# q split in bf16 halves before it is turned, and turned by DMA transposes in place of TensorE

**Trace summary.** How to read it: one execution, slowest core, us unless ns; L and a number is a source line. 1 busy time by engine, 2 the same in 40 slices (tenths; PEclk the granted TensorE clock), 3 DMA queues, 4 the chain that set the end, 5 groups by cost and what they waited for, 6 DMA issues and landing times.

```text
span 2940.8 us, 49799 instructions; the slowest of 8 cores (2928.3 to 2940.8 us)
## 1 busy us (share of the span) xinstructions
PE 2891.7 (98%) x18008; PEld 1699.2 (58%) x18008; DVE 2107.6 (72%) x2665; ACT 902.5 (31%) x1531; POOL 497.5 (17%) x442
## 2 busy tenths in 40 slices
PE   8999999999999999999999999999999999999998
PEld 3444444444454444456888888888854444444443
DVE  7867698889877777765766666665567767676773
ACT  4444200113343343245444334433311111111112
POOL 0001133331121111121111111111121212121210
PEclk9999999999999999999999999999999999999999
DMA  6577633364343333336445434442643333333331
GB/s 193 181 231 226 205 111 119 112 198 135 94 136 94 101 114 105 91 112 218 147 152 164 157 135 142 157 150 102 221 165 114 144 116 143 124 134 123 135 129 43
DMA packets 176367, 417.17 MB, mean 142 GB/s; under 512 B 13488, under 2 KB 95424, under 8 KB 166144
## 3 DMA queue, kind: packets, MB, share of 16 engines
q1 hardware_dynamic: 135936, 266.38, 28.3%
q0 software_dynamic: 40192, 147.61, 14.4%
HBM read 270.29 MB, written 143.66 MB: 141 GB/s over the span
## 4 chain that ended last, share of the span: by engine, by line
PE 89%; DVE 4%; DMA 3%; issue 2%; ACT 1%; DVEq 0%; SPq 0%; ACTq 0%; POOL 0%; POOLq 0%
PE p L1057 13%; PE p L1059 13%; PE p L1102 13%; PE p L1103 13%; PE p L830 7%; PE p L833 7%; PE p L832 7%; PE p L999 2%; PE p L1004 2%; PE p L1003 2%; PE p L1000 2%; PE p L1001 2%; PE p L1002 2%; DMA gsl<-w2r 1%; DMA gsl<-w1r 1%
## 5 line engine op out<-in xcount | busy, mean ns | idle before, releaser
L1057 PE MATMUL p<-boph,w1s 128*128 128x256 bf16 x3584 | 782.9, 273 | 0.7 <-DVE st L2081 0.5
L1059 PE MATMUL p<-bopl,w1s 128*128 128x256 f16 x3584 | 782.9, 273 | 0.0
L1057 PEld LDWEIGHTS p<-boph,w1s 128*128 128x128 fp8e4 x3584 | 350.7, 98 | 42.7 <-issue 1.9
L1059 PEld LDWEIGHTS p<-bopl,w1s 128*128 128x128 fp8e4 x3584 | 350.6, 98 | 40.5
L1102 PE MATMUL p<-w2b,fS 128*128 128x512 fp8e4 x768 | 292.7, 381 | 4.1 <-DVE rb L2232 4.1
L1103 PE MATMUL p<-w2b,lS 128*128 128x512 fp8e4 x768 | 292.6, 381 | 0.0
L1102 PE MATMUL p<-w2b,fA 128*128 128x512 fp8e4 x512 | 194.0, 379 | 0.0
L1103 PE MATMUL p<-w2b,lA 128*128 128x512 fp8e4 x512 | 194.0, 379 | 0.0
L2088 DVE TENSOR_TENSOR lA<-fA 128x2048 f16<-128x2048 f32 x48 | 139.8, 2912 | 63.0 <-DMA fA<-hd 63.0
L2088 DVE TENSOR_TENSOR lS<-fS 128x2048 f16<-128x2048 f32 x64 | 169.5, 2649 | 5.1 <-DVE fS L2102 0.5
L833 PE MATMUL p<-wqT_,xlo 128*128 128x512 bf16 x448 | 170.1, 380 | 0.0
(11 more groups left out here) (332 smaller groups left out, 5811.9 us busy)
## 6 DMA issues: line engine op xcount, KB each, us to landing
hd<-st POOLq DMA_DIRECT2D x128, 512.0 KB, 5.8
fA<-hd SPq DMA_DIRECT2D x64, 1024.0 KB, 6.8
gsl<-w1r SPq DMA_DIRECT2D x32, 512.0 KB, 4.9
gsl<-w2r SPq DMA_DIRECT2D x32, 512.0 KB, 5.3
wsl<-w1r SPq DMA_DIRECT2D x32, 512.0 KB, 3.9
xt<-xtm SPq DMA_DIRECT2D x32, 512.0 KB, 3.6
x1bd<-x POOLq DMA_DIRECT2D x32, 512.0 KB, 3.0
x1td<-x1T POOLq DMA_DIRECT2D x32, 512.0 KB, 4.3
```

The source lines that it names most:

```text
L1057: e.matmul(bank[:, 0:256], w1s[:, j, i, c, :], boph[g % 2][:, i, c, :], start=(not adds and c == 0), stop=False, skip_group_check=adds)
L1059: last = e.matmul(bank[:, 0:256], w1s[:, j, i, c, :], bopl[g % 2][:, i, c, :], start=False, stop=(c == 3), skip_group_check=adds)
```

**Old kernel.**

- time, median of 3 runs: 2942.4 us
- profiled execution: 2942.53 us
- its span, slowest core: 2940.8 us
- TensorE (PE) busy: 2891.7 us, 98%
- VectorE (DVE) busy: 2107.6 us, 72%
- ScalarE (ACT) busy: 902.5 us, 31%
- GpSimd (POOL) busy: 497.5 us, 17%
- chain of waits: share of PE, DVE, DMA: 89%, 4%, 3%
- DMA queue of SyncE (SP): share of the DMA engines' time: 28.3%

**Computes.**

```python
# x: (16, 2048, 1024); 16 heads of 64; weights 1024x1024; feed-forward 4096
q, k, v = x @ Wq.T + bq, x @ Wk.T + bk, x @ Wv.T + bv    # split in heads
q_kern, k_kern = exp(q - max(q)), exp(k - max(k))          # max over a head
kv    = einsum('bhsd,bhse->bhde', k_kern, v)
denom = einsum('bhqd,bhd->bhq', q_kern, sum_s(k_kern)) + 1e-6
y     = einsum('bhqd,bhde->bhqe', q_kern, kv) / denom
x1    = layernorm(x + y @ Wo.T + bo)
h     = relu(x1 @ quantize(W1).T + b1)     # quantize: -1, 0, 1
out   = layernorm(x1 + h @ quantize(W2).T + b2)
```

**Change tried.** After the normalisation ScalarE writes the bf16 high part of q with tokens still on partitions (q_hi), VectorE subtracts it for the low part (q_lo), and SyncE issues two DMA transposes a tile, one for each part, straight into qTh and qTl (turn_q). The parts lie in the memory of qb, in unit 0 elsewhere, so that the next unit's additions into qb wait for the transposes to land. The transposes on TensorE, their PSUM banks and the reads of them are gone. The order on ScalarE and VectorE around the first M is new, and the second kv is turned at unit 4 instead of 2. The semaphores d_qt are those of an earlier load, which leaves them at QT0. The diff, without the other semaphores' names and with short context:

```diff
@@ -38,6 +38,7 @@
 NSLAB = 64
+QT0 = 16 * NSLAB // 2
@@ -295,7 +296,22 @@
-    qprod = stack(AT_WV + 8192 * 3 + 16384 + 12288, AT_X, [("qprod", [128, D], F32)])["qprod"]
+    at_qb = AT_WV + 8192
+    at_qprod = AT_WV + 8192 * 3 + 16384 + 12288
+    qprod = stack(at_qprod, AT_X, [("qprod", [128, D], F32)])["qprod"]
+    m = stack(at_qprod, AT_X, [("qh00", [128, D], BF16), ("ql00", [128, D], BF16)])
+    qh_first, ql_first = [m["qh00"]], [m["ql00"]]
+    m = stack(at_qb, AT_X, [("qh0", [128, D], BF16), ("ql0", [128, D], BF16),
+                            ("qh1", [128, D], BF16), ("ql1", [128, D], BF16)])
+    qh, ql = two(m, "qh"), two(m, "ql")
+    m = stack(AT_RA + 36864, SB_END, [("qh01", [128, D], BF16), ("ql01", [128, D], BF16)])
+    qh_first.append(m["qh01"])
+    ql_first.append(m["ql01"])
+    def q_parts(n, r):
+        return (qh[r], ql[r]) if n else (qh_first[r], ql_first[r])
     m = stack(AT_RA, SB_END, [("bq_r", [128, D], F32), ("ksrep", [128, D], F32),
...
@@ -518,10 +535,6 @@
     def token_tile(n, r):
         return 2 * n + 1 - r
-    def q_banks(n, r):
-        return PB[2 * r:2 * r + 2] if n == NM - 1 or (n == 0 and r == 0) else PB[4 + 2 * r:6 + 2 * r]
     def tiles(u):
@@ -594,6 +607,16 @@
             e.dma_start(out=xt[r][:], in_=xtm[t // NT, t % NT, :, :]).then_inc(d_xt[r], 16)
+        def turn_q(n, r):
+            hi, lo = q_parts(n, r)
+            if n:
+                e.wait_ge(t_o, 2 * (n - 1) + r + 1)
+            e.wait_ge(s_qh, 2 * n + r + 1)
+            e.dma_start_transpose(out=qTh[r][:], in_=hi[:]).then_inc(d_qt[r], 16)
+            e.wait_ge(v_ql, 2 * n + r + 1)
+            e.dma_start_transpose(out=qTl[r][:], in_=lo[:]).then_inc(d_qt[r], 16)
         def load_ksrep(si):
@@ -719,16 +742,22 @@
                 load_quarters(0)
+            if n == 1:
+                turn_q(0, 0)
+                turn_q(0, 1)
             if n:
+                turn_q(n, 0)
                 load_xt(n, 0)
+                turn_q(n, 1)
                 load_xt(n, 1)
...
                 load_ksrep(1)
-            if n == 4:
+            if n == 6:
                 load_wo(1, range(4))
-        e.wait_ge(t_qtr, 4 * NM)
+        for r in range(2):
+            e.wait_ge(d_qt[r], QT0 + 32 * NM)
         for j in range(4):
@@ -875,7 +904,7 @@
         def q_product(n, i):
...
                 e.wait_ge(d_wkq[i], 32)
-            if n == 3 and i in (2, 3):
+            if n == 5 and i in (2, 3):
                 e.wait_ge(v_kvt, 4)
@@ -925,7 +954,7 @@
             else:
-                e.wait_ge(v_qe, 18)
+                e.wait_ge(v_qe, 30)
             for rr in range(2):
@@ -950,38 +979,15 @@
                     e.wait_ge(d_wvq[pr - 4], 32 if pr == 4 else 48)
-                if k == 14 and si == 0:
-                    q_transposed(0, 0)
                 bank = mbank[k % 4]
...
-        def q_transposed(n, r):
-            e.wait_ge(v_qn, 2 * n + r + 1)
-            if n == 0 and r == 0:
-                e.wait_ge(v_qe, 11)
-            elif n == 0:
-                e.wait_ge(v_ml, 16)
-            elif n == NS:
-                e.wait_ge(v_ml, 24)
-            elif n == NM - 1:
-                e.wait_ge(v_qe, 6 * NM)
-            else:
-                e.wait_ge(v_o, 4 * (n - 1) + 2 * r + 2)
-            banks = q_banks(n, r)
-            for rr in range(2):
-                for k in range(4):
-                    c = 4 * rr + k
-                    last = e.transpose(banks[rr][:, k * 128:(k + 1) * 128],
-                                       qs[r][:, c * 128:(c + 1) * 128], ident[:])
-                last.then_inc(t_qtr, 1)
         def o_proj(n, r):
             si = n // NS
-            e.wait_ge(v_qTl, 4 * n + 2 * r + 2)
+            e.wait_ge(d_qt[r], QT0 + 32 * (n + 1))
             if 1 <= n <= NM - 2:
@@ -990,11 +996,6 @@
                     e.wait_ge(v_ml, 16 * si + (14 if c == 0 and r == 0 else 16))
-                if n == 0 and r == 0 and c == 5:
-                    q_transposed(0, 1)
-                if n == NM - 2 and r == 1 and c == 5:
-                    q_transposed(NM - 1, 0)
-                    q_transposed(NM - 1, 1)
                 sp = c == NP - 1
@@ -1006,8 +1007,10 @@
         def x1_transposed(n, r, banks):
             e.wait_ge(s_ln1, 6 * (2 * n + r + 1))
-            if n < NM - 1:
-                e.wait_ge(v_qTl, 4 * (n + 1) + 2 * r + 2)
+            if n == NS - 1:
+                e.wait_ge(v_ml, 24)
+            elif n == NM - 2:
+                e.wait_ge(v_qe, 6 * NM)
             for rr in range(2):
@@ -1130,15 +1133,9 @@
                         kv(NM - 1)
-                    elif n >= 2:
-                        q_transposed(n - 1, 0)
-                        if n > 2:
-                            q_transposed(n - 1, 1)
                 elif i == 3:
...
                         kv_transposed(0, (p6, p7))
-                    elif n == 2:
-                        q_transposed(1, 1)
                 elif i == 4:
@@ -1153,7 +1150,7 @@
                 o_proj(n - 1, 0)
-                if n == 2:
+                if n == 4:
                     kv_transposed(1, (p2, p3))
@@ -1244,8 +1241,6 @@
                 pr, hf = divmod(k, 2)
-                if k == 14 and si == 0:
-                    q_hi(0, 0)
                 e.wait_ge(t_m, 16 * si + k + 1)
@@ -1297,12 +1292,8 @@
         def q_hi(n, r):
-            for rr in range(2):
-                e.wait_ge(t_qtr, 4 * n + 2 * r + rr + 1)
-                if n:
-                    e.wait_ge(t_o, 2 * (n - 1) + r + 1)
-                e.activation(qTh[r][:, 4 * rr:4 * rr + 4, :].rearrange("p a b -> p (a b)"),
-                             q_banks(n, r)[rr][:, :], AF.Identity).then_inc(s_qTh, 1)
+            e.wait_ge(v_qn, 2 * n + r + 1)
+            e.activation(q_parts(n, r)[0][:], qs[r][:], AF.Identity).then_inc(s_qh, 1)
         def x1_turned(n, r):
@@ -1459,20 +1450,16 @@
                 ln1_sum(n - 2, 1)
-            if n != 1:
+            if n == 0 or n > 2:
                 q_start(n)
             if n == 2:
-                q_hi(1, 0)
                 q_hi(1, 1)
...
             if n == 1:
-                kv_hi(0)
+                q_hi(0, 0)
                 m_hi(0, range(16))
                 q_hi(0, 1)
-            elif n > 2:
-                q_hi(n - 1, 0)
-                q_hi(n - 1, 1)
             if n >= 2:
@@ -1481,16 +1468,22 @@
                 q_start(1)
+                kv_hi(0)
             q_exp(n, 1)
-            if n:
+            if n == 1:
+                ln1_sum(0, 0)
+                q_hi(1, 0)
+                q_start(2)
+                ln1_rest(0, 0)
+            elif n:
+                q_hi(n, 0)
+                q_hi(n, 1)
                 ln1_sum(n - 1, 0)
...
                 ln1_rest(n - 1, 0)
-            if n == 2:
+            if n == 4:
                 kv_hi(1)
-        q_hi(NM - 1, 0)
-        q_hi(NM - 1, 1)
         x_operand_hi(0, 1)
@@ -1934,8 +1927,8 @@
                 cols = slice(hf * 512, hf * 512 + 512)
-                if k == 14 and si == 0:
-                    q_lo(0, 0)
+                if k == 12 and si == 0:
+                    e.wait_ge(d_qt[0], QT0 + 32)
                 e.wait_ge(s_mh, 16 * si + k + 1)
@@ -1953,12 +1946,16 @@
         def q_c22(n):
...
             e.wait_ge(v_qe, 6 * n + 2)
+            if n > 1:
+                e.wait_ge(d_qt[0], QT0 + 32 * n)
             add(qb[0][:, 512:1024], p3[:, :], u3q[:]).then_inc(v_qe, 1)
         def q_c11(n):
...
                 e.wait_ge(d_bkvq, 64)
+            elif n > 1:
+                e.wait_ge(d_qt[1], QT0 + 32 * n)
             add(qb[1][:, 0:512], p0[:, :], bq_r[:, 0:512]).then_inc(v_qe, 1)
         def q_c21(n):
@@ -1980,7 +1977,7 @@
             if n:
-                e.wait_ge(t_qtr, 4 * (n - 1) + 2 * r + 2)
+                e.wait_ge(s_qh, 2 * (n - 1) + r + 1)
             e.tensor_tensor(heads(qs[r]), heads(qb[r]), one(nm[r]).broadcast_to([128, H, HD]),
@@ -2003,12 +2000,9 @@
         def q_lo(n, r):
-            for rr in range(2):
-                e.wait_ge(s_qTh, 4 * n + 2 * r + rr + 1)
-                e.scalar_tensor_tensor(qTl[r][:, 4 * rr:4 * rr + 4, :].rearrange("p a b -> p (a b)"),
-                                       q_banks(n, r)[rr][:, :], 1.0,
-                                       qTh[r][:, 4 * rr:4 * rr + 4, :].rearrange("p a b -> p (a b)"),
-                                       op0=OP.mult, op1=OP.subtract).then_inc(v_qTl, 1)
+            hi, lo = q_parts(n, r)
+            e.wait_ge(s_qh, 2 * n + r + 1)
+            e.tensor_tensor(lo[:], qs[r][:], hi[:], op=OP.subtract).then_inc(v_ql, 1)
         def o_out(n, r):
@@ -2404,23 +2398,25 @@
         q_bias(0, 1)
-        q_max(0, 1)
         w += 1
...
         q_c22(1)
+        q_max(0, 1)
         kv_lo(0)
...
         q_c11(1)
+        q_lo(0, 0)
         q_c21(1)
...
         q_norm(0, 1)
+        q_lo(0, 1)
         q_bias(1, 0)
         q_max(1, 0)
-        q_lo(0, 1)
         q_bias(1, 1)
```

(34 more changed lines are left out.)

**Outcome.** The edit saved 0.52% of the run time.

The changed kernel takes 2922.35 us, the median of 20 runs, against 2942.28 us for the kernel before, also of 20. The ratio is 0.9948, with a 95% interval from 0.9934 to 0.9962. In some executions, whatever the kernel, the cores of one die or both show a lower granted clock and take longer: those over 1.5% above the fastest count in the medians and not in the ratios (5 of the 20 after, 2 of the 20 before; the others' medians are 2921.24 and 2942.1 us), but three of 2944 to 2951 us after, at a clock near 0.98, still count in this ratio, so it stands a little nearer to 1 than the medians.

What follows compares the result with a forecast made beforehand. The prediction took the kernel to be bound by TensorE, busy 98% of the span: 2942 us less 28 for the transposes plus 2 for waits (8 in place of 5.9) gave 2916 us, range 2903 to 2942.

Steps and rivals of the forecast that it cites:

- The price of the transposes: Query projection stage: sixteen float32 transposes of q cost TensorE 1.75 us, so removing 256 saves 28 us, all on the path.
- The DMA transposes hide in the steady units: Steady units: two DMA transposes in a row need 7 to 11 us, hidden behind a unit's seven products of 18 us.
- The opposite outcome that was feared: Steady units: DMA transposes take 10 us or more, one at a time; 14 units lose 5 us each, about 2986 us.
- The waits around the first M: Around the first M and at the last unit: 8 us of new waits replace 5.9 us of old ones.
- Which path is longer there: First M and last unit: normalised q over ScalarE, VectorE and a DMA takes longer than from TensorE; 8 us of waits.
- The last unit: Last unit, where no products follow to hide the DMA transposes: waits expected, within the 8 us shared with the first M.
- The work of ScalarE and VectorE: Both engines do about the same work reading from SBUF as from PSUM before; no time added to the sum.

**Why the prediction was nearly right, and where it was off.**

The forecast was 2916 us with a range of 2903 to 2942, and the kernel takes 2922.35 instead of 2942.28 us. Direction and range were right. The main cause of the gain is that 256 float32 transposes, at 1.75 us for sixteen, left TensorE, which was busy 98% of the span and had no room for them: 28 us by that price. With three quarters of them left out of the kernel before, and nothing else new, two runs gave 2921.38 and 2923.83 us; with 208 transposes of x1 added to the changed kernel it took 2945.36 us, as long as the kernel before. Some 8 us were given back, mostly around the first M (the matrix kv Wo of the first sequence) and in the unit behind it, in waits for VectorE and in the lower clock behind them.

- **The price of the transposes** (28 us from the start of sixteen transposes to the start of the product behind them): right. A steady unit went from 42.34 to 40.60 us, 1.74 us for sixteen. It would have been wrong to take the mean of one instruction in the profile, 276 ns, since their times overlap.
- **The DMA transposes hide in the steady units** (two in a row 7 to 11 us, against 18 us of products): right, with room to spare. They land 3.2 to 3.3 us after issue in the median, and in the unit looked at a tile's two were there 4.5 us after the first was issued, some 25 us before they were read. The opposite outcome that was feared, 10 us each and one at a time, did not happen: the slowest landed after 7.6 us on the slowest core.
- **The waits around the first M** (8 us of new waits in place of 5.9): this is the term that was mis-sized. TensorE's waits in the stage of q grew from 10 to 19 us on the slowest cores, and the stretch that makes the first M and the one from there to the output projection of unit 1 gave back 4.1 + 3.7 = 7.8 us where the sum had 2.
- **Which path is longer there**: named as the normalised q over ScalarE, VectorE and a DMA to TensorE. That path was waited for 1.1 us in all. What got longer is other work in VectorE's queue. The largest wait, 7.6 us, is for x1 of unit 0, where seven of the cores had waited 4.7 to 5.0 us before: its mean, two operations of 0.15 us, stands behind the normalisation and the low part of q of the next unit. ScalarE had the sum ready at 735.7 us, and VectorE came to the mean at 742.74:

```profile
735.51 0.19 ACT L1315 ACTIVATION_READ_ACCUMULATOR junk<-x 128x1 f32 x1
742.74 0.15 DVE L2020 TENSOR_SCALAR lnt<-lnt 128x1 f32<-128x1 f32 x1
```

Moving the mean forward alone brought the wait to 4.3 us and the stretch between the output projections of units 0 and 1 from 51.4 to 48.0, about its length before (50.3) less the transposes (2.6).

- **The first M**: the low part of q, 2.04 us there, now stands before M's own subtractions on VectorE, and TensorE waits 4.0 us where it waited 1.5. With the mean moved and this part put behind the first two subtractions, the wait came in two pieces, 1.3 and 2.3 us, and the kernel took 2921.57 us, no better than with the mean moved alone. VectorE has no gap there in that run, so its work seems to be more than fits; that isn't shown, since no run took any away.
- **The clock**: not in the sum. Behind the wait for the first M it fell to 0.64 and 0.68 as means of 5 us from 687 to 697 us, where it was 1.00 before, and M's matmuls started 0.43 us apart instead of 0.215. (In the unit behind it fell before too, on the slowest core to 0.73 from 737 to 742 us, after a wait of 2.3 us for the normalised q.) It fell on all eight cores after. With the wait split as above it stayed at 1.00 on three cores of eight, with the mean moved alone on two, and there the stretch of the first M took 54.3 us on the mean against 56.5 on the cores where it fell: the lower clock is worth about 2 us there, and splitting the wait isn't shown to prevent it. At the second M TensorE waited 2.1 us where it waited 1.0, and from 1020 to 1030 us the clock was 0.79 and 0.87, where it was 1.00 before.
- **The last unit**: a wait for the DMA was expected and none came. The feed-forward's start waits instead for the last x1, 1.5 to 2.6 us.
- **The work of ScalarE and VectorE** (about the same from SBUF as from PSUM before): right for the subtractions themselves, 39.9 us against 41.0 in the stage of q. VectorE as a whole is busy 16.8 us more on the slowest core, 14 on the mean of the cores; about half of the 14, by the estimate in the last section, is waiting for GpSimd.
- **The moved kv** was not in the sum at all. With the second kv turned at unit 2 again, as before, the kernel took 2925.28 us; the move is worth 1.6 us of the stretch around unit 2.

What stays open: the start and the end of the kernel, which the change doesn't touch, were 1.9 and 1.4 us shorter in the profiled run. In the profiles of the five further kernels the start took 642.5 to 645.4 us (643.8 before) and the end 788.6 to 789.7 (790.5 before), so 3 us of the gain may not be the change's. Feed-forward 1 took 787.1 to 787.8 us in the changed kernel and the four made from it, and 785.6 and 785.5 in the kernel before and the one made from that: these 2 us recur with the change, and the wait for the last x1 is about as long.

**What to carry to other kernels.**

When TensorE is full, work that isn't matmul is worth its whole time there, and a DMA with 25 us to spare took it here without a wait in the steady units; price it by the start of the next matmul, not by the mean of one instruction. Then look where the pipeline fills, at the first unit and the first M: an order of engines that has room in every steady unit can be short there, and small operations that another engine waits for should stand in front of long ones in the queue. Moving work within a queue that has no gap only moves the wait.

**What the runs showed of the hardware.**

The subtraction for the low part of q on VectorE, which reads two tensors of 128x1024 in SBUF, took 1.22 us in 31 of 32 cases on each core. The one at the first M took 2.04 to 2.65 us on the eight cores of the changed kernel and 2.65 to 3.29 us in the run that moved it, each time while GpSimd added a bias to such tensors. After the change, on the slowest core:

```profile
685.81 2.04 DVE L2005 TENSOR_TENSOR ql<-qs,qh 128x1024 bf16<-128x1024 f32 x1 [0.65 <-ACT qh L1296]
```

```profile
684.01 2.75 POOL L2583 TENSOR_TENSOR xt<-xt,bo_r 128x1024 f32<-128x1024 f32 x1 [23.98 <-PE p L986]
```

The first is VectorE's timeline, the second GpSimd's, its first addition of two. This addition ended at 686.76 and the subtraction at 687.85, 1.09 us later. On all 16 cores of the two runs the subtraction ended 1.08 to 1.09 us behind the end of the addition that was under way when it started, however long it had taken by then. The Trainium skill (SBUF — State Buffer, section SBUF: two separate sides) says that VectorE and GpSimd share a pair of ports which one of them holds for a whole instruction, and that it counts for an operation of VectorE with two SBUF inputs against one of GpSimd that reads SBUF. The trace agrees: the subtraction gets through when the addition has ended. No run took the addition away. By an estimate from the traces, on the mean of the cores, the instructions of VectorE in the stage of q that took over 0.2 us longer than usual for their kind were 14.8 us over it before and 21.9 after, and nearly all of them (123 of 124 before, all 145 after) began while GpSimd was adding. So a part of VectorE's busy time seems to be time in which it is blocked.
